# Weights sent in pieces behind the state rows of a selective scan, and the projections around it reordered

## The chip, the cores and the metric

The kernel runs on all 8 cores of one Trainium2 chip, with the same program on each. Every core handles 4 of the 32 samples and all of the weights; the cores don't exchange data. The metric is the device time of one launch in microseconds, taken from the slowest core.

## The reference, cut to what matters

For each sample, 64 image patches (a convolution with stride 16) and 77 text tokens are joined to 141 tokens of width 192. Two blocks follow, each added to its input and each behind a layer norm without weights.

The first block is a selective scan with a gated feed-forward:

```
z = h @ W_in.T;  z = z * sigmoid(h @ W_gate.T)              # 384 channels
xdbl = z @ W_xproj.T; dt_in, Bm, Cm = split(xdbl, 96, 16, 16)
dt = softplus(dt_in @ W_dt.T + b_dt);  A = -exp(A_log)      # 16 states
h[l] = exp(dt[l]*A) * h[l-1] + dt[l]*z[l]*Bm[l]             # for each channel and state
y[l] = sum over the states of h[l]*Cm[l]  +  D_skip * z[l]
x = x + y @ W_out.T;  x = x + (silu(hf @ Wg.T) * (hf @ Wu.T)) @ Wd.T
```

The second block is attention with 12 heads, an MLP (192 to 768 to 192, exact gelu) and a mixture of 4 experts of the same size, of which each token takes the best two. All is in float32.

## The kernel before, in words

A core works on two groups, A and B (g = 0, 1), of two samples each, so 282 tokens (N) in tiles of 128, 128 and 26. Channels lie on partitions for the scan: 384 channels are 3 slabs (MD) of 128.

**The scan.** For each of 16 states (S), counted j = 0 to 15 for A and 16 to 31 for B, these steps run on five engines:

- SyncE sends the row pair bc (B and C of state j, broadcast from the DRAM tensor state_rows to 128 partitions, 282 KB) into buffer j % 4 (L478). It first waits until POOL is done with row j - 4 (s_hc, L477).
- ScalarE computes abar = exp(dt * A) in three activations ("dec", L853 on, recorded at L771), three buffers, so dec j waits for recurrence j - 3.
- VectorE makes the product u * B in PSUM ("bx", L1126), which waits for the row of bc, and the recurrence ("rec", L1135), a scan over tokens, which waits for abar and, with 4 ring buffers, for the sum of state j - 4.
- POOL multiplies the states by C ("hc", L1264). It waits for the recurrence of state j and also for the product of state j + 1 (L1259 on).
- TensorE adds the result up in PSUM with an identity matrix ("sum_s", L601). After the 16th, VectorE adds the sum to acc ("y", L1146), which holds D_skip * z ("acc": POOL for A, ScalarE for B).

Around it: "z" is the gated input projection, "xp" gives dt_in, B and C of all states (evacuated by ScalarE into xd), and rows 96 to 127 of xd are written to state_rows (L473). "dt" is the projection of dt; "dtend" is the softplus: Exp and Ln on ScalarE with two table loads, then VectorE. "setup" prepares weights of the feed-forward and of the attention on ScalarE. "wout" is the projection after the scan, then come norm and scale, "tr" (transposes on TensorE), "gu" and "dn" (feed-forward), and the attention of group A ("qp", "qk", "v", "S", ...), while the scan of B goes on. Experts are "e1", "eo" at the end.

**What sets the order.** The instruction order of TensorE, ScalarE, VectorE and POOL is written out by hand in the lists of ORDER (L149 on). "A.dt*3" means three units of kind dt of group A. Each engine works through its list in order and waits on semaphores; the engines are otherwise free. Banks of PSUM follow from TensorE's list (place_banks). SyncE (L453 on) issues every DMA, on one queue, in program order: the loads of the front, "z", "xp" and "ffn"; then for each group the write of state_rows, a wait for it, and 16 rows of bc. After certain rows it issues further weights with load(): the list "attn" (place, split, wqk, wv, wo, pick, mb2; 1352 KB) behind row 3, "mlp" (mw1, mw2, gw, eb2, earlier; 1359 KB) behind row 5, and both halves of an expert (768 and 576 KB) behind row 7 into slot 0 and behind row 9 into slot 1:

```
for g in range(G):
    sp.wait_ge(e_xpj.sem, e_xpj.at(g))
    sp.dma_start(state_rows[g]..., xd[g][R:R + 2 * S, :])
    sp.wait_ge(s_rows.sem, s_rows.at(g))
    for j in range(S * g, S * g + S):
        if j >= NBC: sp.wait_ge(s_hc.sem, j - NBC + 1)
        ...
```

The attention weights are first used by setup (ScalarE), the MLP's by "m1", and the experts' by "w1" on ScalarE, each behind a wait on a semaphore that counts the whole list.

Of the kernel before, what the change touches and what calls it, by code (L numbers as in the profile page):

```python
# [12 lines left out]
ACT = mybir.ActivationFunctionType  # L13
# [7 lines left out]
B = BATCH // NCORES  # L21
# [7 lines left out]
G = B // GB  # L29
# [31 lines left out]
for _name, _w in (("w1n", 2), ("wfn", 2), ("g1", 2), ("b1", 2), ("g2", 2), ("b2", 2), ("bdt", MD),  # L61
# [7 lines left out]
           "wv": (2, E), "wo": (MC, E), "mw1": (2, HID), "mw2": (MM, E), "gw": (2, NEXP)}  # L69
LOADS = {"first": ["vec", "ident"], "z": ["win", "wgate"], "xp": ["wxp", "wdt"],  # L70
# [73 lines left out]
def place_banks():  # L144
# [6 lines left out]
        "A.conv B.conv A.tr A.z*3 B.tr A.xp A.dt*3 B.z*2 A.sum_s B.z A.sum_s*3 B.xp A.sum_s*2 B.dt A.sum_s B.dt "  # L151
        "A.sum_s B.dt A.sum_s*8 A.wout*3 B.sum_s*2 A.tr B.sum_s A.gu*2 B.sum_s A.gu*2 B.sum_s*2 A.dn*3 B.sum_s*3 A.tr A.qp*3 "
        "A.v A.qk B.sum_s A.qk*5 B.sum_s A.qk*4 B.sum_s A.qk*2 A.v*2 A.S A.v B.sum_s A.S*2 B.sum_s A.S*5 A.mt "
        "A.pl B.sum_s A.mt A.S2*2 B.sum_s A.S2*2 A.pl B.wout*3 A.ctx A.S2*4 B.tr A.sum B.gu*4 A.ctx B.dn A.sum "
# [5 lines left out]
    ACT_: in_order(  # L160
        "A.tr A.z*3 B.tr A.xp A.dt*3 A.dtend A.dec*2 B.z*2 A.dec*2 B.z A.dec B.acc A.dec B.xp A.dec*2 B.dt A.dec B.dt "
        "A.dec B.dt A.dec B.dtend A.dec A.setup A.dec A.setup A.dec*3 B.dec*6 A.tr B.dec A.gu B.dec A.gu B.dec A.gu*2 B.dec*3 A.tr B.dec A.qp*3 B.dec "
# [4 lines left out]
    DVE_: in_order(  # L167
        "A.conv A.norm A.scale B.conv A.x1 B.norm B.x1 B.scale A.z*3 A.dt*3 A.dtend A.bx A.rec A.bx B.z A.rec A.bx B.z "
        "A.rec A.bx A.rec A.bx B.z A.rec A.bx A.rec A.bx A.rec A.bx A.rec A.bx A.rec A.bx A.rec A.bx A.rec "
        "A.bx A.rec A.bx A.rec A.bx A.rec A.bx A.rec B.dtend A.bx A.rec B.bx B.rec B.bx A.y B.rec A.wout*3 B.bx A.norm "  # L170
        "A.scale B.rec B.bx B.rec B.bx B.rec B.bx A.gu B.rec B.bx A.gu*2 B.rec B.bx A.gu A.dn B.rec B.bx A.dn*2 "
        "B.rec B.bx A.norm A.x3 A.scale B.rec B.bx B.rec B.bx A.qp*3 B.rec B.bx B.rec B.bx B.rec B.bx A.S B.rec "
        "B.bx A.S*7 B.rec A.pl B.y A.w1 A.pl B.wout A.w1 B.wout*2 B.norm B.scale A.sum B.gu*4 B.dn A.sum B.dn*2 "
        "B.norm A.ow*3 B.scale B.x3 B.qp*3 B.S*4 A.m2 B.S*2 A.m2 B.S*2 A.m2 A.norm B.pl A.scale A.xs A.gate A.top "
        "A.cbt A.b2*3 B.sum B.pl A.w1 A.eo*3 A.w1 B.sum A.eo*2 B.ow*3 A.eo B.m2*3 B.norm A.eo B.scale A.eo*2 B.xs "
        "A.eo B.gate B.w2 A.eo B.top B.gl*3 B.cbt B.gl*3 A.eo B.b2*3 B.w2 B.gl*4 B.eo B.w1 B.eo B.gl*2 B.eo "
        "B.gl*3 B.w1 B.eo B.gl B.eo B.gl*2 B.eo B.w2 B.gl*5 B.eo B.gl B.w2 B.eo*5"),
# [31 lines left out]
def early_fusion_program(nc, dram, out):  # L209

    state_rows = nc.dram_tensor("state_rows", (G, 2, S, N), F32, kind="Internal").ap()
    with ExitStack() as ctx:
# [223 lines left out]
        def _(sp):  # L436
# [6 lines left out]
            def expert_weights(x, slot):  # L443
                first_layer(x, slot)
                second_layer(x, slot)

# [23 lines left out]
            for g in range(G):  # L470

                sp.wait_ge(e_xpj.sem, e_xpj.at(g))
                sp.dma_start(state_rows[g].rearrange("a s n -> (a s) n"), xd[g][R:R + 2 * S, :]).then_inc(s_rows.sem, 16)  # L473
                sp.wait_ge(s_rows.sem, s_rows.at(g))
                for j in range(S * g, S * g + S):
# [291 lines left out]
        def _(act):  # L767
# [8 lines left out]
            for item in ORDER[ACT_]:  # L776
# [592 lines left out]
```

## Time and profile before

| | us |
|---|---|
| median of 3 runs | 376.45 (375.97 to 377.31) |
| the profiled execution | 376.99 |
| its span, core 6, the slowest | 375.2 |
| spans of the eight cores | 370.1 to 375.2 |
| TensorE busy | 301.9 |
| VectorE busy | 231.0 |
| ScalarE busy | 168.4 |
| POOL busy | 82.2 |

The span runs from the first to the last instruction of the core; times in rows are us from its start. A row of the timeline has start, duration, engine, line, operation, the operands, the count of merged instructions, and in brackets how long the engine had been idle before it and what ended that. The scan of A takes from 36 to 96 us, that of B from 97 to 188 us; from about 250 us on the experts keep TensorE busy almost without a gap.

### The profile page before, as it was taken

What the parts mean: (1) busy time and instruction counts of PE and PEld (TensorE: products, weight loads), DVE (VectorE), ACT (ScalarE), POOL (GpSimd) and SP (SyncE); (2) the same over time, 40 slices, a digit from 0 to 9 for tenths busy, and PEclk for the clock granted to TensorE, in tenths of its full rate; (3) what the DMA queues carried; (4) which work ended last, traced back from release to release, by engine and by line L of the source; (5) the groups of instructions that cost most, each with busy time, mean ns of one, the idle gap of its engine ahead of it and who ended that gap; (6) DMA issues with size and microseconds to landing.
All of it is one profiled execution on the core that took longest, in us unless ns stands there. A gap on an engine that the chain in (4) does not pass through costs nothing.

```text
span 375.2 us, 4856 instructions; the slowest of 8 cores (370.1 to 375.2 us)
## 1 busy us (share of the span) xinstructions
PE 301.9 (80%) x1758; PEld 219.7 (59%) x1758; DVE 231.0 (62%) x410; ACT 168.4 (45%) x345; POOL 82.2 (22%) x71
## 2 busy tenths in 40 slices
PE   2785584755673996796988889996999999999997
PEld 2653342312251662543565666674898888879996
DVE  1635986699668777989466573285362502487571
ACT  1128371895213322580244207616577051496760
POOL 0160353353515335343102011002000100100000
PEclk9999597869578799899569999996899999999999
DMA  7925888855631422130000000000042020022230
GB/s 169 239 110 71 236 203 231 214 81 60 106 46 33 94 47 58 50 64 0 2 0 3 0 0 2 0 2 0 14 157 63 2 63 3 0 67 104 65 88 24
DMA packets 15652, 25.94 MB, mean 69 GB/s; under 512 B 1864, under 2 KB 12276, under 8 KB 15628
## 3 DMA queue, kind: packets, MB, share of 16 engines
q1 hardware_dynamic: 15628, 25.63, 29.0%
q8 instruction: 14, 0.23, 0.3%
q14 instruction: 10, 0.08, 0.1%
HBM read 25.12 MB, written 0.51 MB: 68 GB/s over the span
## 4 chain that ended last, share of the span: by engine, by line
PE 52%; DVE 18%; DMA 10%; ACT 8%; POOL 4%; issue 4%; SPq 3%; DVEq 0%; POOLq 0%; ACTq 0%
PE P L534 14%; DMA bc<-state_rows 7%; PE P L601 5%; PE P L539 5%; DVE ring L1135 5%; PE P L540 4%; DVE P L1126 3%; POOL ring L1264 3%; DVE mf L1182 2%; PE P L738 2%; PE P L762 2%; PE P L763 2%; PE P L761 2%; DMA state_rows<-xd 2%; PE P L686 2%
## 5 line engine op out<-in xcount | busy, mean ns | idle before, releaser
L601 PE MATMUL P<-ring,ident 128*128 128x462 f32 (+1 forms) x128 | 65.8, 647 | 38.0 <-POOL ring L1264 38.0
L1264 POOL TENSOR_TENSOR ring<-ring,bc 128x846 f32<-128x846 f32 x32 | 58.5, 1827 | 94.0 <-DVE P L1126 86.5
L601 PEld LDWEIGHTS P<-ring,ident 128*128 128x128 f32 x128 | 26.6, 225 | 65.0 <-POOL ring L1264 50.2
L1135 DVE TENSOR_TENSOR_SCAN ring<-abar,P 128x852 f32<-128x852 f32 x32 | 61.6, 1925 | 3.2 <-ACT abar L771 2.6
L771 ACT ACTIVATE abar<-dt,negA 128x282 f32<-128x282 f32 x96 | 43.2, 521 | 34.2 <-DVE ring L1135 29.7
L1126 DVE TENSOR_TENSOR P<-zu,bc 128x846 f32<-128x846 f32 x32 | 33.6, 1051 | 9.4 <-DMA bc<-state_rows 6.7
L771 ACT ACTIVATE ge<-P,vec 128x282 f32<-128x282 f32 x48 | 24.2, 510 | 20.1 <-PE P L742 19.8
L1243 POOL TENSOR_TENSOR sm<-sm,half 128x6 f32<-128x6 f32 (+1 forms) x8 | 8.8, 1098 | 100.5 <-DVE sm L945 46.0
L534 PE MATMUL P<-ew,ge 128*128 128x192 f32 (+1 forms) x144 | 25.3, 329 | 0.1
L534 PEld LDWEIGHTS P<-ew,ge 128*128 128x128 f32 (+1 forms) x144 | 20.3, 161 | 3.6 <-issue 1.0
L1182 DVE TENSOR_REDUCE mf<-P 71x6 f32<-71x846 f32 (+1 forms) x16 | 15.7, 1029 | 9.6 <-PE P L650 9.6
L1232 DVE SCALAR_TENSOR_TENSOR h0n<-P,comb,h0n 128x192 f32<-128x192 f32 (+1 forms) x24 | 9.9, 412 | 17.8 <-PE P L763 9.6
L762 PE MATMUL P<-second_lo,ge_hi 128*128 128x192 f32 (+1 forms) x72 | 19.2, 267 | 0.0
L763 PE MATMUL P<-second_hi,ge_lo 128*128 128x192 f32 (+1 forms) x72 | 19.2, 266 | 0.0
L761 PE MATMUL P<-second_hi,ge_hi 128*128 128x192 f32 (+1 forms) x72 | 19.2, 266 | 0.0
L1196 DVE RECIPROCAL inverse<-P 128x423 f32<-128x423 f32 x4 | 11.2, 2805 | 11.3 <-PE P L692 11.3
L738 PE MATMUL P<-x_hi,first_hi 128*128 128x282 f32 x48 | 16.3, 339 | 0.9 <-DVE h0n L1232 0.9
L771 ACT ACTIVATE hT<-P,vec 128x282 f32<-128x282 f32 (+1 forms) x16 | 7.7, 532 | 18.4 <-PE P L575 18.4
L771 ACT ACT_TABLE_LOAD x12 | 15.4, 1283 | 0.9 <-PEq L1356 0.7
L771 ACT ACTIVATE pT<-P 71x846 f32<-71x846 f32 (+1 forms) x16 | 12.9, 867 | 4.3 <-PE P L675 4.3
L739 PE MATMUL P<-x_lo,first_hi 128*128 128x282 f32 x48 | 14.6, 303 | 0.0
L741 PE MATMUL P<-x_lo,first_hi 128*128 128x282 f32 x48 | 14.4, 300 | 0.0
(191 smaller groups left out, 617.3 us busy)
## 6 DMA issues: line engine op xcount, KB each, us to landing
bc<-state_rows SPq DMA_DIRECT2D x32, 282.0 KB, 5.3
ew<-in_ew SPq DMA_DIRECT2D x6, 768.0 KB, 4.7
ew<-in_ew SPq DMA_DIRECT2D x6, 576.0 KB, 4.1
w_mw<-in_mw SPq DMA_DIRECT2D x1, 768.0 KB
pT<-in_cw SPq DMA_DIRECT2D x2, 288.0 KB, 4.0
w_mw<-in_mw SPq DMA_DIRECT2D x1, 576.0 KB
w_wgf<-in_wgf SPq DMA_DIRECT2D x1, 512.0 KB, 7.1
w_wup<-in_wup SPq DMA_DIRECT2D x1, 512.0 KB, 7.7
```

Of the source, the lines that this page charges most:

```text
L534: last = mm(P[0:rows, bank, 0:E], lhs[0:krows, kt, t0:t0 + rows], rhs[0:krows, kt, :], start=(j == 0), stop=(j == len(slabs) - 1))
L539: mm(P[:, bank, 0:N], w[:, 0, 128 * m:128 * m + 128], src[:, 0, :], start=True, stop=False)
L601: last = mm(P[:, bank + i, 0:MD * GB * (cols.stop - cols.start)], ident[:, :], h[:, :, cols], start=(k == 0), stop=(k == S - 1))
L738: mm(P[:, bank, 0:N], hi[:, 0, c], xh[:, 0, :], start=True, stop=False)
L761: mm(P[0:rows, bank, 0:E], hi, w_hi, start=(m == 0), stop=False)
L762: mm(P[0:rows, bank, 0:E], hi, w_lo, start=False, stop=False)
L763: last = mm(P[0:rows, bank, 0:E], lo, w_hi, start=False, stop=(m == MM - 1))
L771: return nc.scalar.activation(out_, in_, func, **kw)
L1126: T.tensor_tensor(padded(bx_in_psum()), toks(zu[g][:, :, :]), b_or_c(j, 0), ALU.mult).then_inc(s_bx.sem, 1)
L1135: T.tensor_tensor_scan(ring[:, j % NRING, :], abar[:, j % NABAR, :], bx_in_psum(), 0.0, ALU.mult, ALU.add).then_inc(s_h.sem, 1)
L1182: T.tensor_reduce(dst, src, AX.X, ALU.max, negate=True).then_inc(e_S.sem, 1)
L1264: Q.tensor_tensor(v, v, b_or_c(j, 1), ALU.mult).then_inc(s_hc.sem, 1)
```

## The change

Four things are edited; the instructions of every engine stay the same ones in number and shape.

- SyncE: the lists "attn" and "mlp" are sent in seven pieces, each behind one state's row, from row 3 to row 10 (none behind row 8). The expert in slot 0 goes behind row 12 (first half) and row 14 (second), that in slot 1 behind rows 20 and 21.
- SyncE: state_rows of group B is written behind row 12, in the first scan, no longer after row 15.
- ScalarE: acc of B becomes three units of three activations, each with its own wait on z, between dec 4, 5 and 6; xp and the dt units of B each move one decay later, dtend from behind dec 10 to behind dec 13, both setups behind dec 15.
- TensorE: the three dt units of B stand together behind sum_s 6; before, one behind each of sum_s 5, 6 and 7. VectorE: recurrence 17 ahead of A.y and product 18 behind it; recurrence 18 ahead of A.norm, product 19 and recurrence 19 between A.norm and A.scale. From A.gu on the lists are as before.

```diff
+BEHIND = {3: ("attn", ["place", "split"]), 4: ("attn", ["wqk"]), 5: ("attn", ["wv", "pick", "mb2"]), 6: ("attn", ["wo"]),
+          7: ("mlp", ["mw1"]), 9: ("mlp", ["mw2"]), 10: ("mlp", ["gw", "eb2", "earlier"])}
...
     PE_: in_order(
-        "... A.sum_s*3 B.xp A.sum_s*2 B.dt A.sum_s B.dt "
-        "A.sum_s B.dt A.sum_s*8 A.wout*3 ...
+        "... A.sum_s*3 B.xp A.sum_s*3 B.dt*3 A.sum_s*9 "
+        "A.wout*3 ...
     ACT_: in_order(
-        "... B.z A.dec B.acc A.dec B.xp A.dec*2 B.dt A.dec B.dt "
-        "A.dec B.dt A.dec B.dtend A.dec A.setup A.dec A.setup A.dec*3 B.dec*6 A.tr ...
+        "... B.z A.dec B.acc A.dec B.acc A.dec B.acc B.xp "
+        "A.dec*2 B.dt A.dec B.dt A.dec B.dt A.dec*3 B.dtend A.dec*2 A.setup*2 B.dec*6 A.tr ...
     DVE_: in_order(
-        "... B.dtend A.bx A.rec B.bx B.rec B.bx A.y B.rec A.wout*3 B.bx A.norm "
-        "A.scale B.rec B.bx B.rec B.bx B.rec B.bx A.gu ...
+        "... B.dtend A.bx A.rec B.bx B.rec B.bx B.rec A.y B.bx "
+        "A.wout*3 B.rec A.norm B.bx B.rec A.scale B.bx B.rec B.bx A.gu ...
...
-            for g in range(G):
-
+            def rows_out(g):
                 sp.wait_ge(e_xpj.sem, e_xpj.at(g))
                 sp.dma_start(state_rows[g].rearrange("a s n -> (a s) n"), xd[g][R:R + 2 * S, :]).then_inc(s_rows.sem, 16)
+
+            rows_out(0)
+            for g in range(G):
                 sp.wait_ge(s_rows.sem, s_rows.at(g))
...
-                    if j == NBC - 1:
-                        load(LOADS["attn"], s_load["attn"])
-                    elif j == NBC + 1:
-                        load(LOADS["mlp"], s_load["mlp"])
-                    elif j == NBC + 3:
-                        expert_weights(0, 0)
-                    elif j == NBC + 5:
-                        expert_weights(1, 1)
+                    if j in BEHIND:
+                        stage, names = BEHIND[j]
+                        load(names, s_load[stage])
+                    elif j == S - NBC:
+                        rows_out(1)
+                        first_layer(0, 0)
+                    elif j == S - 2:
+                        second_layer(0, 0)
+                    elif j == S + NBC:
+                        first_layer(1, 1)
+                    elif j == S + NBC + 1:
+                        second_layer(1, 1)
...
                 elif kind == "acc":
 
-                    act.wait_ge(e_z.sem, e_z.at(g))
-                    for m in range(MD):
-                        for t in range(NT):
-                            ins = A(by_block(acc[g][:, m, :], t), own(zu[g][:, m, :], t), ACT.Copy, scale=V("dsk", m))
-                        ins.then_inc(s_acc0[g].sem, 1)
+                    act.wait_ge(e_z.sem, e_z.at(g, k + 1))
+                    for t in range(NT):
+                        ins = A(by_block(acc[g][:, k, :], t), own(zu[g][:, k, :], t), ACT.Copy, scale=V("dsk", k))
+                    ins.then_inc(s_acc0[g].sem, 1)
```

## Rows read from the trace of the kernel before

**Rows 1.** The page's first line.

```profile
span 375.2 us, 4856 instructions; the slowest of 8 cores (370.1 to 375.2 us)
```

**Rows 2.** Timeline of core 6, VectorE, 54 to 128 us.

```profile
54.02 1.93 DVE L1135 TENSOR_TENSOR_SCAN ring<-abar,P 128x852 f32<-128x852 f32 x1 [0.88 <-ACT abar L771]
...
58.66 1.05 DVE L1126 TENSOR_TENSOR P<-zu,bc 128x846 f32<-128x846 f32 x1 [2.71 <-DMA bc<-state_rows]
...
65.35 1.05 DVE L1126 TENSOR_TENSOR P<-zu,bc 128x846 f32<-128x846 f32 x1 [0.56 <-DMA bc<-state_rows]
68.12 1.93 DVE L1135 TENSOR_TENSOR_SCAN ring<-abar,P 128x852 f32<-128x852 f32 x1 [1.72 <-ACT abar L771]
...
75.22 1.05 DVE L1126 TENSOR_TENSOR P<-zu,bc 128x846 f32<-128x846 f32 x1 [2.06 <-DMA bc<-state_rows]
...
81.45 1.05 DVE L1126 TENSOR_TENSOR P<-zu,bc 128x846 f32<-128x846 f32 x1
...
90.61 1.15 DVE L1113 SCALAR_TENSOR_TENSOR dt<-dt,gf 128x282 f32<-128x282 f32 x3
...
97.18 1.05 DVE L1126 TENSOR_TENSOR P<-zu,bc 128x846 f32<-128x846 f32 x1 [1.40 <-DMA bc<-state_rows]
...
103.47 1.16 DVE L1146 TENSOR_TENSOR acc<-acc,P 128x384 f32<-128x384 f32 x3 [2.13 <-PE P L601]
...
127.66 0.45 DVE L1164 SCALAR_TENSOR_TENSOR gf<-gf,P 128x282 f32<-128x282 f32 x1 [2.13 <-ACT gf L771]
```

**Rows 3.** Landings of bc issued at 29 to 31, 49 to 53, 91 to 93, 110 to 170.

```profile
L478 SPq DMA_DIRECT2D bc<-state_rows x4: 386/470/519, 29.2 to 30.7; - x4
...
DMA to landing us min/median/max: 6.4/8.9/12.3
...
DMA to landing us min/median/max: 9.3/9.4/9.4
...
DMA to landing us min/median/max: 5.5/6.6/7.6
...
DMA to landing us min/median/max: 3.2/3.5/4.5
```

**Rows 4.** Timeline of core 6, ScalarE, 65 to 80 us.

```profile
65.90 0.50 ACT L771 ACTIVATE dt<-P,vec 128x282 f32<-128x282 f32 x1 [7.98 <-PE P L593]
...
71.55 1.37 ACT L771 ACTIVATE abar<-dt,negA 128x282 f32<-128x282 f32 x3
...
77.62 1.37 ACT L771 ACTIVATE abar<-dt,negA 128x282 f32<-128x282 f32 x3
78.90 1.04 ACT L771 ACTIVATE w_wup<-w_wup 128x1024 f32<-128x1024 f32 x1
```

**Rows 5.** Windows of core 6: busy of PE, PEld, DVE, ACT, POOL, PEclk, DMA, GB/s.

```profile
43.00:45.00 2.00, 2.00 (x4) 0.84 (x3) 2.00 (x3) 0.00 (x0) 1.52 (x1) 0.50 1.00 373
...
81.00:83.00 2.00, 2.00 (x5) 0.67 (x4) 1.86 (x3) 2.00 (x5) 0.71 (x2) 0.92 1.00 94
250.00:374.00 124.00, 117.35 (x913) 103.38 (x911) 60.59 (x151) 66.24 (x120) 6.83 (x11) 0.96 0.16 49
```

**Rows 6.** Timeline of core 6, TensorE, 90 to 122 us.

```profile
90.76 1.71 PE L601 MATMUL P<-ring,ident 128*128 128x384 f32 x4 [1.41 <-POOL ring L1264]
95.84 3.19 PE L601 MATMUL P<-ring,ident 128*128 128x384 f32 x4 [3.37 <-POOL ring L1264]
...
104.74 5.19 PE L534 MATMUL P<-w_wout,acc 128*128 128x192 f32 x18 [1.30 <-issue]
...
121.56 3.19 PE L601 MATMUL P<-ring,ident 128*128 128x384 f32 x4 [4.96 <-POOL ring L1264]
```

**Rows 7.** Timeline of core 6, SyncE's queue: the second write of state_rows.

```profile
84.90 0.47 SPq L473 DMA_DIRECT2D state_rows<-xd x1
```

**Rows 8.** Timeline of core 6, POOL, 114 us.

```profile
114.38 1.72 POOL L1251 TENSOR_TENSOR h<-h0n,xa 128x192 f32<-128x192 f32 x3
```

**Rows 9.** Timeline of core 2, TensorE, 103 us.

```profile
103.44 3.28 PE L534 MATMUL P<-w_wout,acc 128*128 128x192 f32 x18 [1.30 <-issue]
```

More of the change, by code:

```diff
@@ L150 @@
     PE_: in_order(
[L151 to L154, printed above, removed]
[5 rows of a table removed]
-    ACT_: in_order(
-        "A.tr A.z*3 B.tr A.xp A.dt*3 A.dtend A.dec*2 B.z*2 A.dec*2 B.z A.dec B.acc A.dec B.xp A.dec*2 B.dt A.dec B.dt "
-        "A.dec B.dt A.dec B.dtend A.dec A.setup A.dec A.setup A.dec*3 B.dec*6 A.tr B.dec A.gu B.dec A.gu B.dec A.gu*2 B.dec*3 A.tr B.dec A.qp*3 B.dec "
[4 rows of a table removed]
@@ L167 @@
-    DVE_: in_order(
[L168 to L177, printed above, removed]
+        "A.conv B.conv A.tr A.z*3 B.tr A.xp A.dt*3 B.z*2 A.sum_s B.z A.sum_s*3 B.xp A.sum_s*3 B.dt*3 A.sum_s*9 "
@@ new lines @@
+        "A.wout*3 B.sum_s*2 A.tr B.sum_s A.gu*2 B.sum_s A.gu*2 B.sum_s*2 A.dn*3 B.sum_s*3 A.tr A.qp*3 A.v A.qk "
+        "B.sum_s A.qk*5 B.sum_s A.qk*4 B.sum_s A.qk*2 A.v*2 A.S A.v B.sum_s A.S*2 B.sum_s A.S*5 A.mt A.pl B.sum_s "
+        "A.mt A.S2*2 B.sum_s A.S2*2 A.pl B.wout*3 A.ctx A.S2*4 B.tr A.sum B.gu*4 A.ctx B.dn A.sum B.dn*2 A.ow*3 "
[5 rows of a table added]
+    ACT_: in_order(
+        "A.tr A.z*3 B.tr A.xp A.dt*3 A.dtend A.dec*2 B.z*2 A.dec*2 B.z A.dec B.acc A.dec B.acc A.dec B.acc B.xp "
+        "A.dec*2 B.dt A.dec B.dt A.dec B.dt A.dec*3 B.dtend A.dec*2 A.setup*2 B.dec*6 A.tr B.dec A.gu B.dec A.gu "
[5 rows of a table added]
@@ new lines @@
+    DVE_: in_order(
+        "A.conv A.norm A.scale B.conv A.x1 B.norm B.x1 B.scale A.z*3 A.dt*3 A.dtend A.bx A.rec A.bx B.z A.rec "
+        "A.bx B.z A.rec A.bx B.z A.rec A.bx A.rec A.bx A.rec A.bx A.rec A.bx A.rec A.bx A.rec A.bx A.rec A.bx "
+        "A.rec A.bx A.rec A.bx A.rec A.bx A.rec A.bx A.rec B.dtend A.bx A.rec B.bx B.rec B.bx B.rec A.y B.bx "
+        "A.wout*3 B.rec A.norm B.bx B.rec A.scale B.bx B.rec B.bx A.gu B.rec B.bx A.gu*2 B.rec B.bx A.gu A.dn "
+        "B.rec B.bx A.dn*2 B.rec B.bx A.norm A.x3 A.scale B.rec B.bx B.rec B.bx A.qp*3 B.rec B.bx B.rec B.bx "
+        "B.rec B.bx A.S B.rec B.bx A.S*7 B.rec A.pl B.y A.w1 A.pl B.wout A.w1 B.wout*2 B.norm B.scale A.sum "
+        "B.gu*4 B.dn A.sum B.dn*2 B.norm A.ow*3 B.scale B.x3 B.qp*3 B.S*4 A.m2 B.S*2 A.m2 B.S*2 A.m2 A.norm B.pl "
+        "A.scale A.xs A.gate A.top A.cbt A.b2*3 B.sum B.pl A.w1 A.eo*3 A.w1 B.sum A.eo*2 B.ow*3 A.eo B.m2*3 "
+        "B.norm A.eo B.scale A.eo*2 B.xs A.eo B.gate B.w2 A.eo B.top B.gl*3 B.cbt B.gl*3 A.eo B.b2*3 B.w2 B.gl*4 "
+        "B.eo B.w1 B.eo B.gl*2 B.eo B.gl*3 B.w1 B.eo B.gl B.eo B.gl*2 B.eo B.w2 B.gl*5 B.eo B.gl B.w2 B.eo*5"),
@@ L441, in load @@
                     sp.dma_start(dst[n] if n in dst else W[n][:], dram[n]).then_inc(sem.sem, 16)
-            def expert_weights(x, slot):
-                first_layer(x, slot)
-                second_layer(x, slot)
             def first_layer(x, slot):
```

19 rows, old and new, of the table ORDER are left out of this document.

## The prediction

> **What bounds the kernel now.** I began with the page's first line: the slowest core spans 375.2 us and the eight lie within 5 us [rows 1]. Then I followed VectorE through the first scan, because each of the 32 states costs it one product (L1126) and one recurrence (L1135), and nothing else of that engine's work can pass them. Undisturbed, a state comes every 3.12 us (two in 81.45 minus 75.22) [rows 2]: 1.05 of product, 1.93 of recurrence and two hand-overs of 0.07. But from the sixth product to the wait ahead of y the engine stands still again and again, for two reasons: the rows bc have not landed (0.56 to 2.71 us, four times, 6.7 in all [rows 2]), or ScalarE has not delivered abar (0.88 ahead of the recurrence of state 5, 1.72 ahead of that of state 8 [rows 2]).
>
> The reader should next see why rows land late. Rows 6 and 7, issued at 49.21 and 51.8, took 9.3 to 9.4 us to land [rows 3]; the whole list "mlp" (1359 KB) had been issued just ahead of the first of them, and slot 0 of the experts (1344 KB) went between that pair and the next. Alone in the second scan a row landed in 3.2 to 4.5. So big weights stand ahead of small rows in SP's one queue. ScalarE's waits are of its order: acc of group B is nine activations in one piece ahead of dec 5, and B.dt waited 7.98 us for TensorE [rows 4], which had placed dt behind a sum_s whose own state was late. Behind the first scan VectorE waits 1.40 for row 16 and 2.13 for the last sum_s ahead of y [rows 2]. The last third is another kernel: from 250 us on TensorE is busy 117.35 of 124.00 us [rows 5]; it keeps its length and moves as a block.
>
> **The change part by part.** Numbers are of the profiled slowest core; j is the state counted through both groups.
>
> *Weights in pieces.* The same 32 rows and the same weights are issued; only 2696 KB instead of 5400 go between row 3 and row 10, at most 768 in one place; slot 0 of the experts goes behind rows 12 and 14, slot 1 behind rows 20 and 21. To see whether rows still come late I treat the DMA engines as one server. Weights pass at 373 GB/s (43 to 45 us, DMA share 1.00 [rows 5]): 768 KB is 2.1 us, 576 is 1.6, 384 is 1.05. A row of 282 KB is dearer than its bytes. Rows 0 to 3 landed 6.4 after an issue at 29.2 and 12.3 after one at 30.7 [rows 3], so at 35.6 and 43.0: 2.5 each. Between that and row 10 at 75.2 (its product starts then [rows 2]) lie seven rows and 5400 KB: 32.2 less 14.8 is 17.4, again 2.5 each. The pair issued at 91.6 and 92.0 landed 5.5 and 7.6 later [rows 3]: 2.5 apart. So I take 2.5. Its ends: 2.1, the difference of those two landings uncorrected, and 3.1, from the stretch 81 to 83 where only rows moved, 94 GB/s at a share of 1.00 [rows 5].
>
> With 2.5 the server runs from row 4 at 44.0: ten rows to row 13 (25.0) and the pieces between them (1.05 + 0.97 + 0.79 + 2.1 + 1.6 + 2.1 = 8.5) end at 77.6, while row 13 is wanted at 77.1 (below). No earlier row is worse (row 8 lands 61.4, wanted 61.5; row 10 lands 68.0, wanted 67.8). So 0.5 us of waits stays of 5.33 in the first scan: 44.0 + 10r + 8.5 - 77.1, with r the price of a row. Slot 0's halves cost nothing beyond this; slot 1 goes behind rows 20 and 21 of the second scan, where rows landed in 3.2 to 4.5 [rows 3] and the A group's work makes a state far longer than 3.12 (six products between 90.61 and 127.66 [rows 2]); 2.1 more is covered there. The weights' users are far off: setup is ScalarE's at 79 and later, qp, m1 and w1 beyond 150.
>
> *acc in three pieces, each with its own wait.* The same nine activations; three of them (0.83) between two decays leave dec 5 ready 0.5 us ahead. The 0.88 goes.
>
> *TensorE: B.dt thrice behind sum_s 6; ScalarE: B.dt behind dec 8, 9, 10.* Replayed: recurrence 5 starts at 53.2 instead of 54.02 and each state adds 3.12 (so product j is wanted at 55.2 + 3.12 (j - 6)); product 7 ends at 59.4, POOL's hc 6 at 61.3, sum_s 6 follows. Gaps of 1.41 us between sum_s leave the granted clock at 2.4 GHz (1.71 for one [rows 6]), so the first dt is evacuated from 63.5 on and dec 9 is ready at 65.7, where the unstalled recurrence 9 would start at 65.6. 1.72 becomes 0.1. At 1.2 GHz (3.19 [rows 6]) it would be 2.0 later: 2.1. I take 0.1, as the gap ahead of it is 1.4. dtend stands behind dec 13 and takes 4.7 us (dec 11 at 77.62, less dec 10 at 71.55 and its 1.37 [rows 4]); dec 14 then comes 3 us before recurrence 14 needs it; setup moves behind dec 15, where ScalarE has nothing to do until VectorE has made B.dtend: the dt that B.dec needs is ready some 4 us after dec 15, and setup's four activations, the first of 1.04 [rows 4], take no more than 4.2. It costs nothing; that cover gone, it would be those 4.2.
>
> So ahead of B.dtend (90.61) go 0.88 + 2.71 + 0.56 + 1.72 + 2.06 = 7.93, less the normal hand-over of 0.08 that each contained, 7.5, less 0.1: **7.4**.
>
> *The second group's rows leave behind row 12.* Today the write goes at 84.90 and the read at 91.6 only, as the write takes 6.7 [rows 3, 7]. Its source is there from 55 on. Issued at about 71, it lets row 16 go as soon as hc 12 ends (80.1); it is wanted at 88.3. The **1.4** ahead of product 16 [rows 2] goes; y then starts 8.9 earlier (94.5), with sum_s 14 and 15 still at 1.2 GHz as today (idle 3.37 before, 3.19 each [rows 6]).
>
> *VectorE's order around y.* Recurrence 17 goes ahead of y, into the 2.13 wait (1.93 + 0.1); product 18 goes into the wait for wout; recurrence 18, product 19 and recurrence 19 go between wout's adds and A.scale. The last add of wout keeps its distance to y. From there to A.scale stood one product and 1.00 of waiting for POOL, now two recurrences and a product, which cover that wait: +3.1. So A.scale comes 3.1 later against y, TensorE's A.tr too, but B.sum_s 18 no longer waits for a recurrence and a product behind A.scale: its hc 18 is done 1 us before A.tr. It starts when A.tr ends, 1.6 earlier than today's 121.56 [rows 6], even at 1.2 GHz. A.gu, which stands behind it on TensorE, reaches VectorE 1.4 to 1.6 earlier than 127.66 [rows 2]. At that point the scan stands at product 21 in both kernels and all lists are equal from there, so no state is owed later. I take **1.4**. Queued behind the moved waits: POOL's A.norm and its three adds (1.72 [rows 8]) now stand ahead of hc 18; it has 1 us to spare.
>
> Sum: 7.4 + 1.4 + 1.4 = 10.2 without late rows, 9.7 with the 0.5. Behind A.gu nothing is timed from outside, so it reaches the end whole: the span becomes 365.5. Around the span lie 1.8 us (376.99 run, 375.2 span), and the median is 0.5 under that run: **366.8**.
>
> The term that could be off is the clock. What the rows show: wout's 18 matmuls took 5.19 us on this core and 3.28 on core 2, in the same place [rows 6, 9]. The Trainium skill ("TensorE: Matmul & The Clock Gate", section "What's actually happening") says that the number of slow matmuls differs from run to run of one kernel. By that rule, the trace agrees in that two cores differ, and the sum with a lucky clock would be the third rival's.
>
> **Rivals.** (1) *Rows still late.* A row costs 3.1 where pieces lie between rows: 44.0 + 31 + 8.5 - 77.1 = 6.4 of waits, 372.7. For it: the 94 GB/s; against it: 2.5 in three other places. (2) *The waits were not of the weights*: rows are slow by themselves, and 5.3 + 1.4 stays; only ScalarE's and VectorE's orders pay (10.2 - 6.7 = 3.5): 373.0. Against: 9.4 behind mlp, 3.5 (median) in the second scan. (3) *Clock better than today*: wout at 3.28 (1.9 less) and sum_s 18 at 1.71 (1.5 less): 363.2 at best. (4) *Slower than before*: queueing piles up. With every row behind a piece, no row meets an empty queue, and a row costs what the second of the pair took with all its queueing, 7.6 / 2 = 3.8: 44.0 + 38 + 8.5 - 77.1 = 13.4 of waits, 3.2 over the gain: 379.7. It decides from 3.5 us a row (10.2 / 10 above 2.45). Against it: no row of the trace gives over 3.1. (5) A mixture of (1) and (4) near 3.5 gives no change.
>
> **How the numbers follow.** Forecast 0.60, (1) 0.16, (2) 0.06, (3) 0.10, (4) 0.05, (5) 0.03. A measurement of this kernel can tell about 0.3% (1.1 us) from no change. Faster: 0.60 + 0.16 + 0.06 + 0.10 = 0.92; same 0.03; slower 0.05. The range takes in the forecast with ScalarE's 2.0 and the slowest of eight cores, (3) nearly whole and (1) up to 3.0 a row: 363.0 to 371.5; it leaves out (2), (4), (5) and the end of (1), under 0.2.
>
> **What would show it.** VectorE: at most one or two waits for bc before recurrence 15, none ahead of product 16, none over 0.3 ahead of recurrence 8 or 9; B.dtend at 83 to 84; y at 94 to 96 with no wait; A.gu at 117 to 118. Landings of rows 6 to 10 of 5 to 7 us, not 9 to 10. The stretch from y of group B to the end as long as before. Wrong if rows 8, 10 or 13 are over 1 us late, if dec 9 comes after 67, or if the part from A.gu on grows.

## The result, and the profile after

| | before | after |
|---|---|---|
| median of 20 runs each, us | 376.58 | 374.62 |
| ratio of comparable runs (95%) | | 0.9954 (0.9934 to 0.9975) |
| the slowest core's span in the profiled execution | 375.2 | 372.8 |
| spans of the eight cores | 370.1 to 375.2 | 365.9 to 372.8 |

The change makes the kernel 0.5% faster: 1.7 us by the ratio, 1.96 by the medians of all runs, where 9.7 had been forecast; 374.6 lies outside the range. Runs in which cores of one die were held at a lower clock are left out of every ratio below; two profiles, those of "the weights later still" and of "no weights", are of such runs, and behind y of A only their undisturbed cores are read.

VectorE's timeline of the kernel after, core 7, answers to [rows 2]:

```profile
49.24 0.45 DVE L1107 SCALAR_TENSOR_TENSOR zu<-zu,P 128x282 f32<-128x282 f32 x1 [2.29 <-ACT zu L776]
...
64.17 1.05 DVE L1130 TENSOR_TENSOR P<-zu,bc 128x846 f32<-128x846 f32 x1 [0.17 <-DMA bc<-state_rows]
...
67.95 1.05 DVE L1130 TENSOR_TENSOR P<-zu,bc 128x846 f32<-128x846 f32 x1 [0.77 <-DMA bc<-state_rows]
...
72.32 1.05 DVE L1130 TENSOR_TENSOR P<-zu,bc 128x846 f32<-128x846 f32 x1 [1.37 <-DMA bc<-state_rows]
...
79.06 1.05 DVE L1130 TENSOR_TENSOR P<-zu,bc 128x846 f32<-128x846 f32 x1 [0.60 <-DMA bc<-state_rows]
...
83.86 1.05 DVE L1130 TENSOR_TENSOR P<-zu,bc 128x846 f32<-128x846 f32 x1 [1.79 <-DMA bc<-state_rows]
...
89.90 1.15 DVE L1117 SCALAR_TENSOR_TENSOR dt<-dt,gf 128x282 f32<-128x282 f32 x3
...
95.19 1.05 DVE L1130 TENSOR_TENSOR P<-zu,bc 128x846 f32<-128x846 f32 x1
...
101.49 1.16 DVE L1150 TENSOR_TENSOR acc<-acc,P 128x384 f32<-128x384 f32 x3 [0.17 <-PE P L606]
...
114.39 2.84 DVE L965 TENSOR_SCALAR hn<-xa,sm 128x192 f32<-128x192 f32 x3
...
124.82 0.45 DVE L1168 SCALAR_TENSOR_TENSOR gf<-gf,P 128x282 f32<-128x282 f32 x1 [3.51 <-ACT gf L776]
```

Three readings. ScalarE's two waits ahead of the recurrences are gone, and so is the wait for row 16 (95.19 has no bracket). But the rows bc still come late, now by a little at many products instead of by much at a few: 0.77, 1.37, 0.60 and 1.79 are four of them, ahead of products 9, 10, 12 and 13. And there is a wait that before does not have: 2.29 us at 49.24, for the third z unit of group B. B.dtend starts at 89.90 (90.61 before), y at 101.49 (103.47), A.gu at 124.82 (127.66).

One core's times scatter by a microsecond, so the experiments are told by means over the eight cores of a profiled run. "Rows", "z" and "abar" are VectorE's idle time ahead of B.dtend by what ended it, with hand-overs under 0.1 us left out; for before, 0.5 us ahead of product 16 comes on top.

| us, mean of 8 cores | rows | z | abar | B.dtend | y | A.gu | end |
|---|---|---|---|---|---|---|---|
| before | 5.6 | 0 | 2.3 | 90.5 | 102.1 | 124.9 | 372.5 |
| after | 5.2 | 2.1 | 0.1 | 89.8 | 101.2 | 123.2 | 369.6 |
| forecast | 0.5 | 0 | 0.1 | 83 to 84 | 94.5 | 117 to 118 | |

### The profile page after: what moved, and what is told of

Read it like the earlier page. It is cut to its first block, busy times and chain, and to the rows that moved or that the text cites. A ratio compares the mean times of both kernels' runs of the same rounds, so it can differ in the third digit from the quotient of the medians.

```text
span 372.8 us, 4856 instructions; the slowest of 8 cores (365.9 to 372.8 us)
## 1 busy us (share of the span) xinstructions
PE 303.3 (81%) x1758; PEld 221.5 (59%) x1758; DVE 231.6 (62%) x410; ACT 168.3 (45%) x345; POOL 82.8 (22%) x71
## 4 chain that ended last, share of the span: by engine, by line
PE 57%; DVE 21%; ACT 7%; DMA 6%; issue 5%; POOL 3%; SPq 0%; DVEq 0%; ACTq 0%; POOLq 0%
PE P L539 14%; DVE ring L1139 7%; PE P L544 6%; PE P L545 5%; PE P L606 5%; DMA bc<-state_rows 4%; DVE P L1130 4%; DVE mf L1186 2%; PE P L743 2%; PE P L767 2%; PE P L768 2%; PE P L766 2%; POOL ring L1268 2%; PE P L691 2%; DMA pT<-in_patches 2%
## 5 line engine op out<-in xcount | busy, mean ns | idle before, releaser
L606 PE MATMUL P<-ring,ident 128*128 128x462 f32 (+1 forms) x128 | 64.2, 634 | 30.0 <-POOL ring L1268 30.0
L606 PEld LDWEIGHTS P<-ring,ident 128*128 128x128 f32 x128 | 25.7, 218 | 56.9 <-POOL ring L1268 42.5
L1130 DVE TENSOR_TENSOR P<-zu,bc 128x846 f32<-128x846 f32 x32 | 33.5, 1048 | 7.1 <-DMA bc<-state_rows 4.7
L776 ACT ACTIVATE ge<-P,vec 128x282 f32<-128x282 f32 x48 | 24.2, 510 | 20.1 <-PE P L747 20.0
L744 PE MATMUL P<-x_lo,first_hi 128*128 128x282 f32 x48 | 14.6, 303 | 0.0
L745 PE MATMUL P<-x_hi,first_lo 128*128 128x282 f32 x48 | 14.4, 300 | 0.0
```

The costliest lines, as they stand in the source:

```text
L606: last = mm(P[:, bank + i, 0:MD * GB * (cols.stop - cols.start)], ident[:, :], h[:, :, cols], start=(k == 0), stop=(k == S - 1))
L776: return nc.scalar.activation(out_, in_, func, **kw)
L1130: T.tensor_tensor(padded(bx_in_psum()), toks(zu[g][:, :, :]), b_or_c(j, 0), ALU.mult).then_inc(s_bx.sem, 1)
```

## The experiments

All ratios are to the kernel before, of comparable runs, with their 95% interval. Each kernel has one profile; two profiles of the change itself, told of below, differ by 1.5 us in their waits for rows and by 1.9 us at B.dtend, and smaller differences between profiles say little. The order of telling follows the three places where time was lost.

**The third z unit put back behind product 4.** VectorE's list has one more edit than the prediction went through: the third B.z stands one state earlier. Putting it back, on the changed kernel:

```diff
-A.bx B.z A.rec A.bx B.z A.rec A.bx B.z A.rec A.bx A.rec
+A.bx B.z A.rec A.bx B.z A.rec A.bx A.rec A.bx B.z A.rec
```

> The changed kernel with VectorE's third B.z put back behind product 4 (the change moved it one state earlier, behind product 3, where VectorE now idles 2.1 to 2.3 us for ScalarE's tanh). Theory Z (that wait is paid in full): the idle time ahead of the third z falls to under 0.3, B.dtend starts at 88 instead of 90.0, the whole kernel is about 2 us faster than the changed one, 372.6. Rival R (the rows' transfers set the pace of the first scan, the wait for z only hides part of it): the wait goes, but the waits for rows grow from about 4.7 to 6.5 us, B.dtend stays within 0.5 of 90.0, the time within 0.5 us of 374.6.

The wait for z is gone (0 instead of 2.1), B.dtend comes at 88.6 and y at 100.0, 1.2 us earlier both, between the two theories. The waits for rows grow from 5.2 to 6.1. Against the second profile of the change (3.7 and 87.9) they grow by 2.4, and B.dtend comes no earlier. The ratio is 0.9958 (0.9917 to 0.9999), which can't be told from the change. So within the change no gain from putting the unit back is shown: what VectorE no longer waits for z, it waits for rows.

**The third z unit early, alone, on the kernel before** (the same edit the other way round).

> The kernel before with the third B.z one state earlier on VectorE, nothing else. If this wait is paid in full, 1.8 to 2.2 us ahead of the third z and B.dtend 1.5 to 2 us later than before, 92 to 92.5, kernel 0.3 to 0.5% slower. If it is hidden behind rows that would be late anyway, B.dtend moves by under 0.7 (waits for rows shrink by the rest) and the time is the same.

Ratio 1.0046 (1.0021 to 1.0071): by itself this edit costs 0.5%. VectorE's timeline of this kernel, core 5:

```profile
49.03 0.45 DVE L1094 SCALAR_TENSOR_TENSOR zu<-zu,P 128x282 f32<-128x282 f32 x1 [1.16 <-ACT zu L762]
...
62.30 1.93 DVE L1126 TENSOR_TENSOR_SCAN ring<-abar,P 128x852 f32<-128x852 f32 x1 [3.59 <-ACT abar L762]
```

The unit waits for ScalarE's activation of z (mean over the cores 1.6 us). That starts at 48.60 here and at 48.19 on core 6 of the kernel before, where VectorE comes for it a state later and doesn't wait. On this list ScalarE then runs late in its turn: the waits for abar rise from 2.3 to 5.2, while those for rows fall from 5.6 to 1.5, as the scan is later anyway. B.dtend comes at 91.0 instead of 90.5 and y at 102.0 instead of 102.1, so most of the 1.6 us is absorbed by waits behind it. The profile doesn't show the 0.5% (1.7 us): the profiled run, 374.93 us, was the fastest of eleven. Where the time goes in the others is open.

**SyncE's part alone**, on the kernel before: the pieces, both halves of the experts in their new places, and the early rows_out(1); no list of an engine is touched.

```diff
+BEHIND = {3: ("attn", ["place", "split"]), ... 10: ("mlp", ["gw", "eb2", "earlier"])}
...
-                    if j == NBC - 1:
-                        load(LOADS["attn"], s_load["attn"])
...
+                    if j in BEHIND:
```

> The kernel before with SyncE's part of the change alone: weights in pieces, and the second group's rows written behind row 12. By the prediction's terms 5.33 + 1.4 - 0.5 of waits go and ScalarE's 0.88 and 1.72 stay: 370.4. By theory R (a row costs 3.1 to 3.2 us in the first scan) the waits for rows shrink only by 1 to 3 us: 373.5 to 375.5.

Waits for rows 3.4 instead of 5.6, for abar 3.0 instead of 2.3; B.dtend 89.2, y 100.0. Ratio 0.9965 (0.9906 to 1.0023). The pieces by themselves win a little over 1 us at B.dtend, less than two profiles of one kernel can differ by, as against the 5 that the forecast gave them.

**The weights later still, with the third z back.** attn stays behind rows 3 to 6; mlp goes behind rows 18, 20 and 21, the experts' halves behind 22, 24, 26 and 28.

```diff
-          7: ("mlp", ["mw1"]), 9: ("mlp", ["mw2"]), 10: ("mlp", ["gw", "eb2", "earlier"])}
+          18: ("mlp", ["mw1"]), 20: ("mlp", ["mw2"]), 21: ("mlp", ["gw", "eb2", "earlier"])}
...
-                    elif j == S - NBC:
+                    elif j == 12:
                         rows_out(1)
+                    elif j == 22:
                         first_layer(0, 0)
```

> The z back as in the first, and the MLP's weights and both experts moved to the second scan (rows 18 to 28); only the attention's four pieces stay, behind rows 3 to 6. If the weights are what makes rows late (theory R, and the prediction's premise), the waits for rows ahead of B.dtend fall under 1 us, B.dtend starts at 83 to 84, and the kernel is 8 to 9 us faster than before, 367 to 368. If rows are slow in the first scan by themselves (3 us each with eight cores in step), waits of 3 us or more stay with landings of 5 us and more in rows 8 to 15, and the time is 371 or more.

Waits for rows 0.5, for z 0, for abar 0.3; B.dtend 82.9, y 94.2: the forecast's own 83.2 (90.61 less 7.4) and 94.5. Only one run was comparable, 369.18 us, so there is no interval. Four kernels follow that share out which of the lists matters.

**Only the experts late** (behind 22 to 28; attn and mlp as in the change).

> The changed kernel with the first expert (1344 KB behind rows 12 and 14) moved to the second scan, behind rows 22 and 24, and the second one behind 26 and 28. Theory L (in the first scan a row alone already takes 6 of the 6.4 us that it has, as the run with late weights showed, so whatever bytes follow a row come on top): the waits ahead of rows 13 and 14 (1.3 to 2.8 on a core) go, those ahead of rows 8 to 11 stay; waits ahead of B.dtend 3.0 to 3.5 instead of 5.2, B.dtend at 88. Rival P (the price is of a long queue built up from row 4 on): rows 8 to 11 stay late and 13 and 14 still are by 1 us or more.

Waits for rows 1.7 instead of 5.2: those ahead of products 12 and 13 (0.4 and 1.9 in the mean of the change) are gone, and 1.6 us ahead of products 8 to 11 stay, as theory L has it; B.dtend 86.2. Ratio 0.9889 (0.9857 to 0.9922).

**Only mlp late** (behind 18, 20, 21; slot 0 stays behind rows 12 and 14, slot 1 goes behind 22 and 24).

> The changed kernel with the MLP's weights (1359 KB behind rows 7, 9, 10) moved to the second scan, expert 0 still behind rows 12 and 14. Theory L: rows 8 to 11 come in time or under 0.5 late, the waits ahead of row 13 stay at 1.3 or more; the waits ahead of B.dtend are 1.5 to 2.5, B.dtend at 86 to 87. Rival P: with no queue left from rows 8 to 11, row 13 is in time too and the waits fall under 1.

1.3 us. Products 8 to 10 no longer wait, though attn's pieces are still sent; 0.9 of the rest is ahead of product 13, whose row stands behind the expert's first half. B.dtend 86.0. Ratio 0.9892 (0.9864 to 0.9921).

**Only attn early**: it follows the list "ffn", ahead of all rows.

```diff
             load(LOADS["ffn"], s_load["ffn"])
+            load(LOADS["attn"], s_load["attn"])
```

> The changed kernel with the attention's four pieces (1352 KB) sent right behind the list ffn, into the stretch of 23 to 31 us in which the DMA engines did nothing; the MLP and the experts stay as in the change. Theory L: rows 4 to 7 were not late anyway, so the waits for rows shrink by less than 1.5; theory P (a queue that builds up from row 4): the waits ahead of rows 8 to 11 go, 3 us less, B.dtend at 87. If the attention's load delays the first write of state_rows, the first product of the scan comes later than 36.1.

2.9 us. Attn's pieces are sent behind rows 3 to 6, yet the waits that shrink are those ahead of products 8 to 10, from 2.4 us to 0.4 (1.4 in the second profile of the change). Product 13 waits on (1.4), behind the expert's half. So a queue left by attn seems to be part of the later waits, as theory P has it; at 1.0 to 2.0 us it lies between the two theories and near the scatter. B.dtend 87.7. Ratio 0.9932 (0.9907 to 0.9958), which overlaps with the change's.

**attn early, experts late, third z back.**

> The third z back behind product 4, the attention's weights behind the list ffn, expert 0 and 1 behind rows 22 to 28; only the MLP's pieces (1359 KB, behind rows 7, 9, 10) are left in the first scan. If waits for rows are the main part that the prediction lost, B.dtend comes at 84 to 86 and, in runs where no die is disturbed, the kernel takes 368 to 371, under both kernels. If the time does not fall though B.dtend comes 4 us earlier, it is lost behind it, through TensorE's clock.

2.0 us, products 8 to 11, which stand behind the pieces of mlp; B.dtend 84.7. Ratio 0.9842 (0.9807 to 0.9878).

**No weights among the rows of the first scan**: attn early, mlp behind 18 to 21, experts behind 22 to 28, third z back.

> The third z back, the attention's weights behind the list ffn (in the idle stretch of the DMA engines), the MLP's behind rows 18, 20, 21 and the experts behind rows 22 to 28, so that no weight at all is sent from row 0 to row 17. The premise that weights make rows late: waits for rows ahead of B.dtend under 0.5, B.dtend at 82.5 to 83.5, y at 94 to 95 (the prediction had 83.1 and 94.5), and 365 to 368 where no die is disturbed. The rival, that rows are slow by themselves at one in 3.1 us: waits of 2 us or more.

Waits for rows 0.2, B.dtend 83.2, y 94.7. Ratio 0.9794 (0.9753 to 0.9834), median of the comparable runs 367.9. VectorE's timeline, core 3, in which no product of the first scan waits:

```profile
83.13 1.16 DVE L1109 SCALAR_TENSOR_TENSOR dt<-dt,gf 128x282 f32<-128x282 f32 x3
...
94.72 1.17 DVE L1142 TENSOR_TENSOR acc<-acc,P 128x384 f32<-128x384 f32 x3 [0.17 <-PE P L598]
```

The set side by side, by the weights that are sent among the rows of the first scan:

| kernel | MB | waits for rows, us | for z | B.dtend | ratio |
|---|---|---|---|---|---|
| change | 4.1 | 5.2 | 2.1 | 89.8 | 0.9954 |
| attn early | 2.7 | 2.9 | 1.5 | 87.7 | 0.9932 |
| experts late | 2.7 | 1.7 | 1.8 | 86.2 | 0.9889 |
| mlp late | 2.7 | 1.3 | 1.7 | 86.0 | 0.9892 |
| attn early, experts late, z back | 1.4 | 2.0 | 0 | 84.7 | 0.9842 |
| mlp and experts late, z back | 1.4 | 0.5 | 0 | 82.9 | |
| none, z back | 0 | 0.2 | 0 | 83.2 | 0.9794 |

So the waits are of the weights: with none among the rows they are gone. Whether it also counts where a list stands, the rows with 2.7 and with 1.4 MB suggest, but they lie within or near the scatter. What such a row costs is read from landings. Of the kernel after, core 7, rows 7 to 10, then rows 11 to 13:

```profile
L479 SPq DMA_DIRECT2D bc<-state_rows x4: 360/378/378, 54.7 to 64.0; - x4
DMA to landing us min/median/max: 5.8/6.7/8.3
...
L479 SPq DMA_DIRECT2D bc<-state_rows x3: 365/377/377, 67.2 to 75.4; - x3
DMA to landing us min/median/max: 7.8/8.0/8.5
```

Of the bare kernel (no weights among the rows), core 3, rows 8 to 11:

```profile
L470 SPq DMA_DIRECT2D bc<-state_rows x4: 360/360/360, 55.0 to 64.4; - x4
DMA to landing us min/median/max: 4.1/5.2/6.1
```

And a window of each, in the columns of [rows 5], the change first:

```profile
64.00:84.00 20.00, 13.78 (x30) 5.82 (x30) 15.03 (x11) 16.02 (x36) 9.15 (x6) 0.83 0.86 151
```

```profile
60.00:80.00 20.00, 11.68 (x30) 5.17 (x30) 18.97 (x13) 16.47 (x36) 12.07 (x7) 1.00 0.70 95
```

Row 8 landed as product 8 began (64.17), row 13 as product 13 began (83.86): 19.7 us for five rows and 1359 KB. At 373 GB/s the weights are 3.7, which leaves 16.0, or 3.2 a row. Yet the DMA engines were busy for 0.86 of the stretch, so not all of this is their work: the row is issued only when POOL gives its buffer free, and from there to its product an undisturbed scan leaves 6.4 us. With nothing between, 4.1 to 6.1 of those are used, in the middle 5.2; a piece of 768 KB (2.1 us) ahead of such a row takes it over the limit even if nothing is queued from before. By the engines' busy time alone a row costs 2.6 us in the change (0.86 of 19.7 less 3.7, over five rows), which is about the 2.5 of the prediction, and 2.2 in the bare kernel (0.70 of 3.12).

**The order around y as before, the rest of the change.**

```diff
-B.bx B.rec A.y B.bx A.wout*3 B.rec A.norm B.bx B.rec A.scale B.bx B.rec B.bx A.gu
+B.bx A.y B.rec A.wout*3 B.bx A.norm A.scale B.rec B.bx B.rec B.bx B.rec B.bx A.gu
```

> The changed kernel with VectorE's old order around y (recurrence 17 behind y, products 18 and 19 and recurrences 18 and 19 where they were). If the new order is worth the 1.4 us that was predicted, this is 1.4 slower than the changed kernel, 376.0: from B.dtend to the first A.gu on VectorE 35.0 us or more instead of 32 to 35. If the longer idle time of TensorE ahead of wout and of A.tr eats it up through the half clock in the slowest core, it is within 0.5 of 374.6.

Ratio 0.9972 (0.9942 to 1.0003). Its first scan is the same as the change's, and waits 3.4 for rows where the change waited 5.2. So the profiled runs of one first scan differ by more than a microsecond, and the ratio can't show what the order around y is worth. From y to A.gu alone, this kernel takes 23.9 to 24.2 us on its three cores with wout at 1.2 GHz, the change 23.1 to 23.3 on its four.

**The change once more**, unedited, to see that scatter.

> The changed kernel once more, as it is, to see how much of a profile's waits is chance. One profile of it had 5.2 us of waits for rows ahead of B.dtend in the mean of the eight cores, and that with the old order around y, whose first scan is the same, 3.4. Expected: 3.5 to 5.2, the third z late by 1.5 to 2.2, ratio to before 0.993 to 0.998.

Waits for rows 3.7, for z 1.5; B.dtend 87.9; ratio 0.9958 (0.9923 to 0.9992). The ratio agrees with the first; the sum of the waits differs by 1.5 us. All statements on waits above hold only beyond such a difference: "experts late" and "mlp late" can't be told apart.

**The order around y alone, on the kernel before** (the same edit the other way round).

> The kernel before with VectorE's new order around y alone. The prediction's 1.4, and the 2.13 of waiting ahead of y filled: from B.dtend to the first A.gu of VectorE 33.5 in the mean of the eight cores, without the order 34.7 to 35; the first scan as before (waits for rows 5 to 6). Time 1 to 1.5 under before. If the half clock takes it back, no difference.

Ratio 0.9995 (0.9967 to 1.0022), where 1.4 us (0.4%) had been forecast. From y to A.gu the cores whose wout ran at 2.4 GHz take 20.5 to 21.7 us instead of 22.3, but those at 1.2 GHz, which are the late ones, 23.1 to 23.6 instead of 24.0; and there are five of these, not two. From B.dtend to A.gu the mean is 34.2 where 33.5 had been expected. Part of the reason is seen in one operation, A.scale, of the changed kernel. Its tile hn, first of the change (core 7), then of before (core 6), with the shortest, middle and longest of the three in ns:

```profile
L965 DVE TENSOR_SCALAR hn<-xa,sm x3: 301/309/2394, 114.4 to 116.9; 128x192 f32<-128x192 f32 x2, 26x192 f32<-26x192 f32 x1
```

```profile
L961 DVE TENSOR_SCALAR hn<-xa,sm x3: 637/641/644, 114.4 to 115.6; 128x192 f32<-128x192 f32 x2, 26x192 f32<-26x192 f32 x1
```

POOL's timeline of the change, core 7, beside it:

```profile
113.21 1.67 POOL L1255 TENSOR_TENSOR h<-h0n,xa 128x192 f32<-128x192 f32 x3
114.85 1.81 POOL L1268 TENSOR_TENSOR ring<-ring,bc 128x846 f32<-128x846 f32 x1
```

And TensorE's, core 7, around the transposes that wait for hn:

```profile
102.76 4.95 PE L539 MATMUL P<-w_wout,acc 128*128 128x192 f32 x18 [1.30 <-issue]
...
117.03 0.45 PE L574 MATMUL P<-ident,hn 128*128 128x128 f32 x1 [6.25 <-DVE hn L965]
118.34 3.19 PE L606 MATMUL P<-ring,ident 128*128 128x384 f32 x4
```

The first TENSOR_SCALAR starts at 114.39 and ends at 116.78, when POOL's product for state 18 (114.85 to 116.66) is over; the next two take 0.3 each. Before, the three ran beside POOL's three short adds [rows 8], 0.64 each. The two recurrences and the product that were put ahead of A.scale bring it to the moment where POOL begins its long product. A.scale takes 2.84 us and its first output is out at 116.78, 1.75 us later than 0.64 after the start. TensorE stands idle for 6.25 us ahead of the transposes; of these 1.75 are the long operation's. For the rest, the order itself has put A.scale later behind y, when no sum_s is left to do; on core 6 of before sum_s 17 stands right ahead of the transposes, and the wait is 0.35. The sum_s behind the transposes runs at 3.19, the 1.2 GHz length. The Trainium skill, page "SBUF — State Buffer", section "Who interferes with whom", has this as a rule: VectorE in a two-port mode, which tensor_scalar can enter, and GpSimd use one pair of ports, and whichever comes first has it for the whole instruction. The trace agrees with it in the length of the block: 2394 ns beside the long product, 301 and 309 ns behind it. It doesn't show who came first: the TENSOR_SCALAR starts 0.46 us ahead of the product and still ends behind it, while POOL's third add runs until 114.88. What the runs show by themselves is the match of the two ends, on all eight cores here (2393 to 2401 ns) and in the order alone on the kernel before (2392 to 2397 ns).

**A.scale ahead of recurrence 19, on the changed kernel.**

```diff
-A.norm B.bx B.rec A.scale B.bx B.rec
+A.norm B.bx A.scale B.rec B.bx B.rec
```

> The changed kernel with A.scale one place earlier on VectorE, ahead of recurrence 19. Theory S (in the new order the first of A.scale's three operations, 0.64 us alone, lasts 2.39 because it cannot run beside POOL's hc 18, which starts 0.5 us into it and ends where it ends): A.scale then runs beside POOL's small adds, as in the kernel before; its first operation takes 0.64 again, A.tr starts about 2.5 us earlier against y, and from y to the first A.gu it takes 1 to 2 us less: 19 to 20 with wout at the full clock, 21.5 to 22.3 at half. Rival H (the half clock behind the long idle time of TensorE takes what the order gives): no change in y to A.gu beyond 0.5.

Ratio 0.9865 (0.9832 to 0.9898): 3.3 us better than the change by this one move, and the intervals don't overlap. The tile and TensorE's first transpose, core 2:

```profile
L956 DVE TENSOR_SCALAR hn<-xa,sm x3: 644/647/2418, 113.2 to 114.3; 128x192 f32<-128x192 f32 x2, 26x192 f32<-26x192 f32 x1
```

```profile
114.06 0.45 PE L565 MATMUL P<-ident,hn 128*128 128x128 f32 x1 [3.38 <-DVE hn L956]
```

The first operation takes 0.64 again, on all eight cores, and A.tr starts 2.9 us earlier against y (12.66 us behind it, 15.54 on core 7 of the change). Of that 1.75 are the shorter operation and 1.15 the earlier start of A.scale: the move changes both, and no run parts them. But from y to A.gu only about 0.5 us is won, 22.7 and 22.8 instead of 23.1 to 23.3 at 1.2 GHz (21.6 on a third core), and 20.1 instead of 20.7 in the mean at 2.4 GHz, where 1 to 2 had been expected. By that measure rival H isn't excluded; the ratio speaks for the move, and most of the 3.3 us comes behind A.gu, as is read below.

**The same move on the kernel before with the new order around y.**

> The kernel before with the new order around y and A.scale ahead of recurrence 19 (the new order alone gave 0.9995). Theory S: the predicted 1.4 us and more come back, ratio 0.993 to 0.997, from B.dtend to A.gu 32.5 to 33.2 in the mean instead of 34.2. Rival H: ratio 0.998 to 1.001.

Ratio 0.9938 (0.9902 to 0.9975) where the order without it had 0.9995; the intervals overlap by 0.0008. From B.dtend to A.gu the mean is 34.0, hardly less than the 34.2 without it, where 32.5 to 33.2 had been expected. The timeline and the tile, core 0:

```profile
114.54 3.54 DVE L952 TENSOR_SCALAR hn<-xa,sm 128x192 f32<-128x192 f32 x3 [0.77 <-POOL sm L1234]
...
L952 DVE TENSOR_SCALAR hn<-xa,sm x3: 641/645/2418, 114.5 to 115.7; 128x192 f32<-128x192 f32 x2, 26x192 f32<-26x192 f32 x1
```

A collision of 2.4 us is still there, but the third operation (26 rows) has it; the first two are done 1.3 us after the start, and TensorE can go on with them.

**The bare first scan with A.scale ahead.**

> The kernel whose first scan carries no weights (ratio 0.9794) with the same step. Theory S: another 1 to 2 us, ratio 0.975 to 0.978; the first operation of A.scale 0.64. Rival H: ratio as it was.

Ratio 0.9724 (0.9692 to 0.9757), below the range that was expected, median of the comparable runs 365.4 us: the fastest of all, 2.3% under the change, with the weights out of the first scan, the third z where it was, and A.scale moved. B.dtend 83.9, y 95.3, A.gu 117.2, end 362.4.

The end is set by the slowest of eight cores, so the part behind y is read apart for the cores whose wout ran at 1.2 GHz and for those at 2.4 (number of cores, and us from y of A to the end, the mean over them). Where the clock fell in the midst of wout, on one core in the second profile of the change and on one of "A.scale ahead, on before", the core is put with the second. The last column is the longest of the cores:

| kernel | wout at 1.2 GHz | wout at 2.4 GHz | longest |
|---|---|---|---|
| before | 2: 271.5 | 6: 270.0 | 271.7 |
| order around y alone | 5: 270.0 | 3: 268.3 | 271.4 |
| change | 4: 271.0 | 4: 265.8 | 271.3 |
| change once more | 5: 269.6 | 3: 267.7 | 271.4 |
| bare first scan, six cores | 3: 270.5 | 3: 267.0 | 271.5 |
| A.scale ahead, on the change | 3: 267.5 | 5: 266.6 | 268.0 |
| A.scale ahead, on before | 7: 267.8 | 1: 269.1 | 269.1 |
| A.scale ahead, bare first scan | 5: 267.7 | 3: 266.0 | 267.9 |

In the change's first profile this part became 4.2 us shorter where the clock was up and 0.5 where it was not, in the second 2.3 and 1.9; the cores at 1.2 GHz end last. With A.scale ahead of recurrence 19 the longest core of the change loses 3.3 us, as the ratio does. The difference lies in three places, here by the medians of the cores at 1.2 GHz (fifteen with A.scale ahead, four in the change's first profile): y to A.gu 22.7 instead of 23.2, A.gu to y of B 59.65 instead of 60.7, and from there 185.4 instead of 187.1. In the last two places, which go together, each core has one of two lengths. Over nine profiles with A.scale behind recurrence 19 (the order alone, the change twice, z back, the four with lists moved one or two at a time, the bare first scan) the longer stood on 22 of 34 cores with wout at 1.2 GHz; where A.scale came ahead, on none of 15. With wout at 2.4 GHz it stood on 13 of 36 and on 4 of 9, so there no difference is shown.

## Why the prediction was wrong

*Weights in pieces: wrong, the DMA engines taken as one server that is never idle.* The step "44.0 + 10r + 8.5 - 77.1" with r = 2.5 left 0.5 us of waits; 5.2 and 3.7 were measured in two profiles. The time from landing to landing was 3.2 us a row in the change's own trace, just above the upper end that stood in the text (3.1, rival 1, with a chance of 0.16). As work of the engines 2.5 was about right (2.6). What the sum left out is their idle time: they stand idle for 0.14 of the stretch, because a row can't be issued ahead of its buffer. So the test had to be made for each row: it has 6.4 us and takes 4 to 6 of them by itself. Rival 1's 6.4 us of waits is near what was found, its reason (a dearer row) is not. That a first scan without waits for rows gives 83.2 (90.61 less 7.4) and y at 94.5 was right: 83.2 and 94.7 in the bare kernel.

*acc, dt, dec, setup: right.* ScalarE's waits of 2.6 (2.3 on the mean) became 0.1 and 0.2 in the two profiles, as said; dtend and setup behind later decays cost nothing that the trace shows.

*Overlooked: the third z.* The text held VectorE's lists to be equal but for the order around y. The diff moves the third B.z one state forward, and that was 1.5 to 2.1 us of wait in the change and 0.5% by itself on the kernel before. Rival 1's 372.7 plus this wait is 374.8; measured 374.6. That the two add up is chance: with z put back the time stays where it was.

*The second group's rows early: right.* No product 16 waits, in none of the profiles of the change.

*VectorE's order around y: too high, and with a cost not seen.* The forecast was 1.4 us off y to A.gu with everything at 1.2 GHz. Measured at 1.2 GHz: 0.8 in the first profile of the change and 0.4 in the second (24.0 to 23.2 and 23.6); at 2.4 GHz, 1.7 and 1.3 (22.4 to 20.7 and 21.1). The step named POOL's hc 18 as the operation that now comes right behind the adds, and gave it "1 us to spare" as if it ran freely beside VectorE; the first TENSOR_SCALAR ended only when that product did, 1.75 us later than beside the adds. Alone the order gave nothing that can be measured; with A.scale one recurrence earlier it gave 0.6%, and y to A.gu was 22.7 us, 1.3 less than before, about the 1.4 of the forecast.

*From A.gu on a block: wrong.* Behind y of B all eight cores of before took 187.1; of the change four took 187.2 and four 185.3, with the granted clock stepping down in other places (0.66 in the ten us from 185.53 on core 7, of the longer kind; 1.00 in those from 181.66 on core 5, of the shorter). The counts above go with A.scale's place, on cores with wout at 1.2 GHz only; how it would reach so far is not shown, as nothing was varied behind A.gu, and so the cause of some 2.8 of the 3.3 us is open.

*The clock (rival 3)* had a chance of 0.10 for a gain. Cores with wout at 1.2 GHz were 2 of 8 before, 4 in the change's first profile and 5 in its second, so on the late cores there was none. The number of such cores differs from profile to profile, from 0 (the third z alone) to 7 of eight ("A.scale ahead, on before"), and in most profiles the core that ends last is one of them. The Trainium skill ("TensorE: Matmul & The Clock Gate", section "What's actually happening"), as quoted in the prediction, has the number of slow matmuls vary from run to run; here it varies from core to core of one execution as well.

## What to carry to other kernels

Whether a small transfer comes late is not answered by the rate of the queue alone: compare what it takes by itself with the time between the release of its buffer and its use, and put large weights where that slack is wide, here in the second scan. Before an order is changed, see which instruction of the engine that shares ports with yours is running where the moved one will now start, not only when its inputs are ready. And go through the lists of a diff token by token; the edit that was overlooked here made the kernel before 0.5% slower by itself.

## What the runs showed of the hardware

A TENSOR_SCALAR of 128x192 or 26x192 took 301 to 309 ns undisturbed, 633 to 647 beside POOL's short adds and 2392 to 2421 beside POOL's 1.81 us product: it ended when the product did. A broadcast row of 282 KB with no weights between took 4.1 to 6.1 us from issue to landing, and held the DMA engines at a share of 0.70 for 95 GB/s, where weights had 373 GB/s at 1.00. And the same work behind y of B took one of two lengths, 185.3 or 187.2 us, core by core in one execution, with the granted clock stepping down in different places.
